# A causal-attention and FFN layer on eight cores: a fourth x1 buffer, and new ranks for TensorE's jobs

## The chip, the cores and the metric

One Trainium2 chip, eight cores, each with its own copy of the same program and two of the sixteen sequences; the cores exchange nothing. The metric is the device time of the slowest core in microseconds.

## The reference

x is (16, 2048, 1024) in f32. The layer has two residual steps:

```
x = x + layernorm(attn(layernorm(x)))
x = x + layernorm(ffn(layernorm(x)))
```

`attn` projects to 16 query heads and 4 key and value heads of 64, turns queries and keys by rotary angles, takes the causal softmax of q k / 8 over 2048 positions, and multiplies the result by Wo (1024x1024). `ffn` is one 1024x1024 product, whose matrix is built from four small tensors (a complex product of two tensor-train factors). No layernorm has a scale or shift.

## The kernel before

**Tiles.** A core has two sequences of 2048 rows, cut into 16 tiles of 128 rows each: tiles g = 0 to 31. Tile g attends to the key blocks of its own sequence up to itself, so its attention grows with i = g mod 16: 2(i+1) "units" of one 128x1024 exponential each, 544 in all. The products with weights are the same for every tile: three jobs of projections ("qkv": keys and values together, and two halves of the queries), two of the output matrix ("wo") and two of the FFN ("ffn"), each 128x512 out of a sum over 1024 rows of weights.

**One tile's way.** SyncE loads x (L1457) into one of five x buffers. VectorE takes its statistics (L943), GpSimd makes the rstd and writes x normalised in bf16 (`xb`, L1310), SyncE transposes it by DMA (L1465), TensorE runs the three projections (L770). VectorE multiplies by the cosine and sine tables (L1048, L1050), GpSimd combines them (`rot`, L1337), SyncE transposes k and q (L1476, L1481). ScalarE squares q and k (L1236, L1240), TensorE transposes the norms (`nt`, L860), and VectorE and GpSimd derive from them a bias for the exponential (L1059 to L1081). Then come the scores (L877), the exponential on ScalarE (L1263), the mask of the diagonal block (L1345) and the product with v (L899). VectorE divides (L1091, L1100) into `ctxs`, SyncE transposes it (L1489), TensorE runs wo (L770), VectorE adds the bias into an x1 buffer `x1f` (L1113) and, after a layernorm's statistics, makes x1 there (L1139), which releases the x buffer. GpSimd writes x1 normalised (`x1b`, L1427), SyncE transposes it (L1499), TensorE runs ffn, VectorE copies it out (`fo`, L1166) and makes x2 in the x1 buffer (L1203), GpSimd adds the shift (`y`, L1420), SyncE stores y (L1510), and the x1 buffer is free.

**Rings.** Five x buffers: load g waits for x1 of tile g-5. `X1_BUFS` = 3 x1 buffers: the first step that writes x1f of tile g (`we`, L1111 to L1113) waits for the store of y of tile g-3. Three `qt` buffers: k and q of tile g are transposed only after the scores of tile g-3. `xb`, `xt`, `rot`, `ctxs`, `ctxt`, `x1b` and `x1t` have two.

**Who fixes the order.** Each engine runs a list written out before the program is built. `plan()` makes the five lists by playing the kernel through with costs of its own (216 ns for a full 128x512 matmul, 219 for a pair of halves, 1014 for an exponential, 3300 for a transpose by DMA), and each engine then runs its list strictly in order, with a semaphore wait wherever an input is not certain. For VectorE, GpSimd and SyncE a fixed rank per kind of step decides among those that are ready. On TensorE scores and products with v come as their inputs and banks allow, and the jobs of projections, wo and ffn fill the rest. Which of these jobs is begun is decided in `next_job`: of those whose inputs are ready, the one with the smallest sum of tile number and offset (`q` for projections, `w` for wo, `f` for ffn).

```
        for what, n_half, off in (("qkv", 3, kn["q"]), ("wo", 2, kn["w"]), ("ffn", 2, kn["f"])):
...
                prio = g + off + nb / n_half - (0.3 if nb else 0)
```

`job_inputs` says when an input is ready. For wo this holds the x1 ring too:

```
            return (("ctd", g), old("yo", g - X1_BUFS), old("we", g - 1, nb))
```

**Halves of the array.** A 64-row strip of weights uses half of the array's rows. In mode 64 TensorE runs two strips at once, one on the lower rows for one job and one on the upper rows for the same or another; a job needs 8 strips on each. A job that has finished its strips on one half waits ("parked") for the other. In mode 128 a job takes a full 128-row matmul, as the products with v do. A new job is begun on the upper rows while the lower rows work only if that lower job still has `early` strips to go:

```
                    not isinstance(pick.get(0), dict) or pick[0]["top"] - pick[0][0] >= kn["early"]):
```

In tiles with i < 5 (`SINGLE_UNTIL`) the scores use one pair of PSUM banks, and the jobs have two more; otherwise the scores have two pairs.

Of the kernel before, what the change touches and what calls it, by code (L numbers as in the profile page):

```python
# [21 lines left out]
EB_SLOTS = 24  # L22
X_BUFS = 5
QT_BUFS = 3
X1_BUFS = 3
DENSE_BANKS = 4
SINGLE_UNTIL = 5

# [57 lines left out]
def plan(knobs=None):  # L86


    kn = dict(look=500, early=1, full=1, q=0.0, w=1.6, f=2.8)
    kn.update(knobs or {})  # L90
    done = {}
    clock = {"PE": 0.0, "DVE": 0.0, "ACT": 0.0, "POOL": 0.0, "SP": 0.0}
# [15 lines left out]
    def old(name, g, *rest):  # L108
        return (name, g) + rest if g >= 0 else None

    def first_of_phase(g, j):
# [10 lines left out]
        "norm": ("DVE", 0, 345, 420, phases, lambda g, j: (("rec", g, j), old("ctd", g - 2))),  # L122
        "we": ("DVE", 1, 605, 690, halves, lambda g, nb: (("wo", g, nb), old("yo", g - X1_BUFS))),
        "fe": ("DVE", 1, 600, 690, halves[:2 * LAST], lambda g, nb: (("ffn", g, nb), old("x2", g - 1))),
# [105 lines left out]
    def job_inputs(what, g, nb):  # L230
        if what == "qkv":
            return (("xt", g), ("sub", nb))
        if what == "wo":
            return (("ctd", g), old("yo", g - X1_BUFS), old("we", g - 1, nb))
        return (("x1d", g), old("x2", g - 1), ("fsub", 3))
# [71 lines left out]
    while True:  # L307
# [58 lines left out]
        while clock["PE"] <= t:  # L366
# [101 lines left out]
            else:  # L468
                def begin():
                    job = next_job(t, free)  # L470
                    take(job, free[:1])
                    del free[:1]
                    pos[job[0]] += 1
                    return {"job": job, 0: 0, 64: 0, "top": 7, "begun": False}
# [3 lines left out]
                if act == "f":  # L478
                    if lane[0] is None:
                        lane[0] = begin()  # L480
                    w = lane[0]
# [8 lines left out]
                else:  # L490
# [4 lines left out]
                    for at_row in (0, 64):  # L495
                        if at_row not in pick:
                            continue
                        w, wait = pick[at_row], 0
                        if w == "new":
                            w = begin()  # L500
# [41 lines left out]
def build_nc():  # L542
# [14 lines left out]
    y_d = nc.dram_tensor("y", [NSEQ, T, D], F32, kind="ExternalOutput").ap()  # L557

    order, place, before, _ = plan()

    with contextlib.ExitStack() as st:
        def sb(name, shape, dt):
            return st.enter_context(nc.sbuf_tensor(name, shape, dt))
# [23 lines left out]
        ctxt = sb("ctxt", [128, 2 * D], BF16)  # L587
        x1f = [sb(f"x1f{k}", [128, D], F32) for k in range(X1_BUFS)]
        fo = sb("fo", [128, D], F32)
# [33 lines left out]
        def f32_of(job, lo=0, hi=512):  # L623
            ps, o = home(job)
            return ps[:, o + lo:o + hi]
# [15 lines left out]
        def sem(name):  # L641
            return st.enter_context(nc.semaphore(name))
# [9 lines left out]
        s_x1t = [sem(f"x1t_in{k}") for k in range(2)]  # L652
        s_y = [sem(f"y_out{k}") for k in range(X1_BUFS)]

# [251 lines left out]
        def _(v):  # L906
            upto = {}

            def unmet(semaphore, value):

                if upto.get(semaphore.name, 0) >= value:
                    return False
                upto[semaphore.name] = value
                return True
# [33 lines left out]
            for ev in order["DVE"]:  # L948
# [155 lines left out]
                elif name == "we":  # L1104
# [4 lines left out]
                    if unmet(s_bo, 16):  # L1109
                        v.wait_ge(s_bo, 16)  # L1110
                    if unmet(s_y[g % X1_BUFS], 16 * (g // X1_BUFS)):  # L1111
                        v.wait_ge(s_y[g % X1_BUFS], 16 * (g // X1_BUFS))
                    v.tensor_tensor(out=x1f[g % X1_BUFS][:, cs], in0=f32_of(("wo", g, nb)), in1=bob[:, cs],  # L1113
# [457 lines left out]
```

## Time and profile before

| what | value |
|---|---|
| median of 3 runs (lowest, highest) | 896.63 us (893.82, 898.43) |
| the profiled execution | 898.52 us |
| its span, slowest core (core 6); all cores | 897.0 us; 886.9 to 897.0 us |
| granted TensorE clock, mean of core 6 | 0.949 |
| busy: TensorE, ScalarE, VectorE, GpSimd | 790.5, 623.5, 587.2, 527.4 us |
| 544 exponentials (L1263) | 567.3 us, 1114 ns each |
| HBM read, written | 29.33 MB, 16.78 MB |

An engine's busy time is the union of its instructions. Matmuls are pipelined, so TensorE's busy time also holds the tails of the last one in each run. A row of the timeline merges instructions of one kind that follow each other: start, length, number, and in brackets the idle time before and what ended it. "SPq" is SyncE's queue of DMA issues.

### The profile page before, as it was taken

What the parts mean: (1) busy time and instruction counts of PE and PEld (TensorE: products, weight loads), DVE (VectorE), ACT (ScalarE), POOL (GpSimd) and SP (SyncE); (2) the same over time, 40 slices, a digit from 0 to 9 for tenths busy, and PEclk for the clock granted to TensorE, in tenths of its full rate; (3) what the DMA queues carried; (4) which work ended last, traced back from release to release, by engine and by line L of the source; (5) the groups of instructions that cost most, each with busy time, mean ns of one, the idle gap of its engine ahead of it and who ended that gap; (6) DMA issues with size and microseconds to landing.
All of it is one profiled execution on the core that took longest, in us unless ns stands there. A gap on an engine that the chain in (4) does not pass through costs nothing.

```text
span 897.0 us, 26920 instructions; the slowest of 8 cores (886.9 to 897.0 us)
## 1 busy us (share of the span) xinstructions
PE 790.5 (88%) x9023; PEld 421.9 (47%) x9078; DVE 587.2 (65%) x1352; ACT 623.5 (70%) x683; POOL 527.4 (59%) x752
## 2 busy tenths in 40 slices
PE   2399888989999999989899698999998999998885
PEld 2144444434544555545454344544645555554542
DVE  6778777797675766436468959778765766533533
ACT  2026448338998899899885342866988999988840
POOL 5487676678564756345366777769656655423212
PEclk9799899999999999989999999999999999977988
DMA  9954444445242442131334534345334332211101
GB/s 166 200 88 65 96 77 111 106 98 99 79 106 64 99 98 75 50 75 52 72 71 103 104 92 122 99 84 125 81 81 99 87 87 40 72 25 37 37 14 47
DMA packets 151173, 75.84 MB, mean 85 GB/s; under 512 B 137920, under 2 KB 141152, under 8 KB 151040
## 3 DMA queue, kind: packets, MB, share of 16 engines
q1 hardware_dynamic: 146304, 67.92, 33.1%
q0 software_dynamic: 4736, 6.21, 4.5%
q8 instruction: 76, 1.25, 0.6%
q14 instruction: 57, 0.47, 0.2%
HBM read 29.33 MB, written 16.78 MB: 51 GB/s over the span
## 4 chain that ended last, share of the span: by engine, by line
PE 51%; issue 13%; DVE 11%; POOL 9%; DMA 7%; ACT 7%; DVEq 1%; ACTq 0%; POOLq 0%; SPq 0%
PE dn_ps L770 28%; PE dn_ps L899 10%; PE s_ps L877 10%; ACT e_s L1263 5%; POOL rot L1337 4%; DMA wqkv_s<-wqkv 2%; DMA xf<-x 2%; DVE st L943 2%; DMA ctxt<-ctxs 1%; DVE pb L1050 1%; ACT sqs L1236 1%; PE s_ps L770 1%; DVE x1f L1139 1%; DVE pa L1048 1%; PE dn_ps L860 1%
## 5 line engine op out<-in xcount | busy, mean ns | idle before, releaser
L1263 ACT ACTIVATE e_s<-s_ps,cbias 128x1024 bf16<-128x1024 f32 x544 | 567.3, 1114 | 118.7 <-PE s_ps L877 116.8
L770 PE MATMUL dn_ps<-wqkv_s,xt_s 64*128 64x512 bf16 (+1 forms) x1298 | 257.5, 385 | 20.3 <-DVE wqkv_s L959 13.3
L877 PE MATMUL s_ps<-qt_s,kt_s 64*128 64x512 bf16 x1088 | 219.6, 395 | 12.0 <-ACT e_s L1263 10.6
L899 PEld LDWEIGHTS dn_ps<-v_s,e_s 128*128 128x128 bf16 x4244 | 153.9, 99 | 108.3 <-issue 105.8
L899 PE MATMUL dn_ps<-v_s,e_s 128*128 128x65 bf16 x4244 | 186.6, 196 | 15.5 <-ACT e_s L1263 9.5
L770 PE MATMUL dn_ps<-wffn_s,x1t 64*128 64x512 bf16 (+1 forms) x947 | 190.4, 397 | 4.4 <-DMA x1t<-x1b 2.0
L770 PE MATMUL dn_ps<-wo_s,ctxt 64*128 64x512 bf16 (+1 forms) x903 | 182.2, 389 | 8.5 <-DMA ctxt<-ctxs 5.3
L770 PEld LDWEIGHTS dn_ps<-wqkv_s,xt_s 64*128 64x128 bf16 (+1 forms) x1324 | 94.8, 96 | 90.0 <-issue 38.9
L1345 POOL TENSOR_SCALAR_AFFINE_SELECT e_s<-e_s 128x512 bf16<-128x512 bf16 x128 | 80.4, 652 | 58.5 <-ACT e_s L1263 58.2
L1337 POOL TENSOR_TENSOR rot<-pa,pb 128x256 bf16<-128x256 f32 (+1 forms) x96 | 73.2, 762 | 63.6 <-DVE pb L1050 62.8
L1236 ACT ACTIVATE sqs<-rot 128x1024 bf16<-128x1024 bf16 x32 | 33.7, 1054 | 109.0 <-POOL rot L1337 108.8
L877 PEld LDWEIGHTS s_ps<-qt_s,kt_s 64*128 64x128 bf16 x1088 | 61.7, 94 | 94.1 <-issue 75.3
L770 PEld LDWEIGHTS dn_ps<-wffn_s,x1t 64*128 64x128 bf16 (+1 forms) x958 | 70.4, 98 | 54.8 <-issue 21.4
L770 PEld LDWEIGHTS dn_ps<-wo_s,ctxt 64*128 64x128 bf16 (+1 forms) x917 | 69.1, 96 | 55.0 <-issue 21.8
L943 DVE BATCH_NORM_STATS2 st<-x1f 128x6 f32<-128x512 f32 x128 | 85.1, 682 | 2.8
L1166 DVE COPY fo<-dn_ps 128x512 f32<-128x512 f32 x61 | 41.0, 684 | 65.1 <-PE dn_ps L770 64.7
L1113 DVE TENSOR_TENSOR x1f<-dn_ps,bob 128x512 f32<-128x512 f32 x61 | 41.3, 686 | 52.2 <-PE dn_ps L770 51.7
L1337 POOL TENSOR_TENSOR rot<-pb,pa 128x256 bf16<-128x256 f32 (+1 forms) x96 | 74.5, 776 | 0.0
L1048 DVE TENSOR_TENSOR pa<-dn_ps,cos_s 128x512 f32<-128x512 f32 (+1 forms) x91 | 53.8, 591 | 19.4 <-PE dn_ps L770 18.6
L1382 POOL TENSOR_TENSOR rs<-ve,power 128x1 f32<-128x1 f32 x32 | 17.6, 550 | 70.1 <-DVE ve L946 70.1
L1139 DVE SCALAR_TENSOR_TENSOR x1f<-x1f,rs,xf 128x1024 f32<-128x1024 f32 x32 | 42.3, 1322 | 21.8 <-POOL rs L1368 21.6
L1050 DVE TENSOR_TENSOR pb<-dn_ps,sin_s 128x512 f32<-128x512 f32 (+1 forms) x91 | 53.6, 589 | 0.0
(100 smaller groups left out, 769.3 us busy)
## 6 DMA issues: line engine op xcount, KB each, us to landing
xf<-x SPq DMA_DIRECT2D x32, 512.0 KB, 3.7
y<-x1f SPq DMA_DIRECT2D x31, 512.0 KB, 2.8
wqkv_s<-wqkv POOLq DMA_DIRECT2D x6, 512.0 KB, 21.9
wo_s<-wo POOLq DMA_DIRECT2D x2, 1024.0 KB, 22.8
bob<-bo POOLq DMA_DIRECT2D x1, 512.0 KB, 13.0
y<-x1f SPq DMA_DIRECT2D x2, 256.0 KB, 2.1
ctxt<-ctxs SPq DMA_TRANSPOSE x31, 3.1
x1t<-x1b SPq DMA_TRANSPOSE x31, 3.1
```

The lines of the kernel that those rows point to most:

```text
L770: mm = t.matmul(f32_of(job), src, w[rows, m * width + nb * 512:m * width + (nb + 1) * 512], start=start, stop=stop, tile_position=(at, 0))
L877: mm = t.matmul(ps[:, o + 512 * b:o + 512 * b + 512], ktv[rows, H, kv_slot(g, blk)], qt[g % QT_BUFS][rows, 4 * H * 128:(4 * H + 4) * 128], ...
L899: mm = t.matmul(ps[:, o + h * 65:o + (h + 1) * 65], esb[:, es + h * 128:es + (h + 1) * 128], vsb[:, at:at + 65], start=(idx == 0 and h == ...
L943: v.bn_stats(out=dst[:, 6 * nb:6 * nb + 6], in_=src[:, 512 * nb:512 * nb + 512]).then_inc(out_sem, 1)
L1048: v.tensor_tensor(out=bass.AP(pa[q % 3], 0, [[512, 128], [64, w], [2, 32], [1, 2]]), in0=src, in1=bass.AP(cost, i * 32, [[512, 128], [0, w ...
L1050: v.tensor_tensor(out=bass.AP(pb[q % 3], 0, [[512, 128], [64, w], [2, 32], [1, 2]]), in0=src, in1=bass.AP(sint, i * 32, [[512, 128], [0, w ...
L1113: v.tensor_tensor(out=x1f[g % X1_BUFS][:, cs], in0=f32_of(("wo", g, nb)), in1=bob[:, cs], op=ALU.add).then_inc(v_we, 1)
L1139: v.scalar_tensor_tensor(out=x1f[g % X1_BUFS][:], in0=x1f[g % X1_BUFS][:], scalar=rs2[g % 2][:, 0:1], in1=xf[g % X_BUFS][:], op0=ALU.mult, ...
L1236: a.activation(out=sqs[:], in_=rot[g % 2][:, 0:1024], func=AF.Square, accum_out=qkp[g % 2][:, 0:1]).then_inc(a_sq, 1)
L1263: a.activation(out=bass.AP(esb, ea, [[E_WIDTH, 128], [eb - ea, 2], [1, 512]]), in_=bass.AP(ps, o, [[2048, 128], [512, 2], [1, 512]]), func ...
L1337: op = p.tensor_tensor(out=out, in0=in0, in1=in1, op=ALU.subtract)
L1345: p.affine_select(out=esb[:, es:es + 512], in_=esb[:, es:es + 512], pattern=[[0, 4], [1, 128]], compare_op=ALU.is_ge, fill=zero, base=0, c ...
```

## The change

`X1_BUFS` goes from 3 to 4. That adds one 128x1024 f32 buffer and one semaphore for stores, and every `X1_BUFS` in the conditions above, in the planner and on the engines, becomes 4. Three knobs of `plan` change: `early` from 1 to 4, `w` from 1.6 to 5.2, `f` from 2.8 to 7.2. The five lists are planned anew with them. No computation is changed.

```diff
-X1_BUFS = 3
+X1_BUFS = 4
...
-    kn = dict(look=500, early=1, full=1, q=0.0, w=1.6, f=2.8)
+    kn = dict(look=500, early=4, full=1, q=0.0, w=5.2, f=7.2)
```

## Rows read from the trace of the kernel before

**Rows 1.** Busy time by stage: us, PE, PEld, DVE, ACT, POOL, PEclk, DMA share, GB/s

```profile
65.00:218.00 153.00, 138.01 (x1396) 67.32 (x1404) 118.10 (x286) 89.42 (x104) 109.17 (x159) 0.96 0.46 96
218.00:462.00 244.00, 228.90 (x2841) 126.84 (x2857) 146.60 (x340) 218.26 (x232) 134.56 (x194) 0.97 0.33 76
462.00:625.00 163.00, 145.52 (x1569) 75.62 (x1576) 130.05 (x315) 88.59 (x101) 118.84 (x172) 0.97 0.43 100
625.00:864.00 239.00, 222.45 (x2748) 123.97 (x2756) 129.91 (x297) 217.31 (x228) 118.32 (x168) 0.94 0.28 64
```

**Rows 2.** Waits in 65 to 218 us: us in total, times, longest us

```profile
ACT e_s L1263 <- PE s_ps L877: 34.0, 32, 5.5
ACT sqs L1236 <- POOL rot L1337: 29.9, 5, 19.8
```

**Rows 3.** Waits in 462 to 625 us

```profile
ACT e_s L1263 <- PE s_ps L877: 39.0, 37, 5.8
ACT sqs L1236 <- POOL rot L1337: 31.1, 5, 11.6
```

**Rows 4.** ScalarE's timeline at tiles 7, 20 and 21: start us, us, instruction [idle before]

```profile
164.84 1.11 ACT L1263 ACTIVATE e_s<-s_ps,cbias 128x1024 bf16<-128x1024 f32 x1 [0.29 <-PE s_ps L877]
185.78 1.06 ACT L1236 ACTIVATE sqs<-rot 128x1024 bf16<-128x1024 bf16 x1 [19.83 <-POOL rot L1337]
...
196.54 5.31 ACT L1263 ACTIVATE e_s<-s_ps,cbias 128x1024 bf16<-128x1024 f32 x5
...
521.67 1.11 ACT L1263 ACTIVATE e_s<-s_ps,cbias 128x1024 bf16<-128x1024 f32 x1 [5.82 <-PE s_ps L877]
...
539.40 1.11 ACT L1263 ACTIVATE e_s<-s_ps,cbias 128x1024 bf16<-128x1024 f32 x1 [0.83 <-PE s_ps L877]
...
559.42 2.10 ACT L1263 ACTIVATE e_s<-s_ps,cbias 128x1024 bf16<-128x1024 f32 x2
```

**Rows 5.** SyncE's queue, its timeline: DMA issues at tiles 7 and 18

```profile
133.84 0.35 SPq L1510 DMA_DIRECT2D y<-x1f  x1
135.73 1.57 SPq L1465 DMA_TRANSPOSE xt_s<-xb  x1
...
490.40 1.24 SPq L1489 DMA_TRANSPOSE ctxt<-ctxs  x1
...
523.28 6.36 SPq L1510 DMA_DIRECT2D y<-x1f  x2
...
538.89 0.34 SPq L1458 DMA_DIRECT2D xf<-x  x1
```

**Rows 6.** DMA issues of the page, median us from issue to landing

```profile
ctxt<-ctxs SPq DMA_TRANSPOSE x31, 3.1
```

**Rows 7.** TensorE's timeline, 136 to 158 us

```profile
136.97 0.41 PE L770 MATMUL dn_ps<-wo_s,ctxt 64*128 64x512 bf16 x2
...
157.12 0.37 PE L770 MATMUL dn_ps<-wqkv_s,xt_s 64*128 64x512 bf16 x1
```

**Rows 8.** TensorE's timeline, 507 to 550 us

```profile
507.66 1.67 PE L770 MATMUL dn_ps<-wqkv_s,xt_s 128*128 128x512 bf16 x7 [0.16 <-issue]
516.10 0.66 PE L860 MATMUL dn_ps<-eyef,qkp 128*128 128x128 f32 x2 [6.76 <-ACT sqs L1240]
...
523.16 1.36 PE L770 MATMUL dn_ps<-wqkv_s,xt_s 64*128 64x512 bf16 x10
...
528.04 0.38 PE L770 MATMUL dn_ps<-wo_s,ctxt 64*128 64x512 bf16 x1
...
542.97 7.06 PE L770 MATMUL dn_ps<-wqkv_s,xt_s 128*128 128x512 bf16 x49
```

**Rows 9.** Waits of SyncE's queue, whole span

```profile
SPq L1509 <- POOL x1f L1420: 126.0, 22, 19.2
```

**Rows 10.** Lines L1400 and L1352: duration ns min/median/max, first and last start us

```profile
L1400 POOL TENSOR_SCALAR rs<-rs,mv x32: 260/1348/1365, 88.8 to 877.4; 128x1 f32<-128x1 f32 x32
...
L1352 POOL TENSOR_SCALAR rs<-rs,mv x32: 258/264/1713, 10.5 to 739.7; 128x1 f32<-128x1 f32 x32
```

## The prediction

> **What bounds the kernel now.** I read the busy time by stage first. I cut the span where ScalarE's sequence of exponentials changes its character: before tile 0's first exponential (0 to 65 us), the short tiles of sequence one (65 to 218), its long tiles (218 to 462), the short and the long tiles of sequence two (462 to 625, 625 to 864), and the end. The reader is to see two regimes [rows 1]. In the long stretches ScalarE is busy 218.3 of 244 and 217.3 of 239 us: a long tile has up to 32 exponentials of 1.1 us, and they set the pace. In the short stretches ScalarE works only 89.4 of 153 and 88.6 of 163 us, while TensorE shows 138.0 and 145.5 us and VectorE 118.1 and 130.1. Nothing is full there; time is lost in waits.
>
> Then I read the waits of the short stretches. In both, the largest of ScalarE are for scores and for the rotated projections: 34.0 and 29.9 us in the first [rows 2], 39.0 and 31.1 in the second [rows 3]. ScalarE's timeline shows where. After tile 6's last exponential (ends at 165.95) it waits 19.83 us for tile 7's rotation and starts tile 7's exponentials at 196.54: a hole of 30.6 us. The same before tile 21 (540.5 to 559.4: 18.9) [rows 4]; other holes are smaller.
>
> Why are the projections late? Two causes, and the change aims at one each. **Rank.** Tile 7's x was ready transposed at about 139 (issued 135.73 [rows 5]; these transposes land after some 3.1 us [rows 6]), but TensorE ran wo 3 from 136.97 on, then ffn 2, wo 4, and the first projection of tile 7 only at 157.12 [rows 7]. By the weights of before wo 3 ranks at 3+1.6, projection 7 at 7. The same at 528: wo 18, ffn 16 and wo 19 come between projection 21's first third (523.16) and its rest (542.97) [rows 8]. **Ring.** Tile 18's attention output was transposed by the issue at 490.40, yet wo 18 starts at 528.04, just after the store of y 15 issued at 523.28 (tile 18 takes tile 15's x1 buffer); meanwhile TensorE stands idle 6.76 us before 516.10, waiting for ScalarE's squares. x1 of tile 18 then releases the x buffer for load 23, issued at 538.89 [rows 5, 8]. At tile 3 the gate was y 0: its store is issued at 133.84, and wo 3 starts at 136.97 [rows 5, 7].
>
> **The change part by part.**
>
> The fourth x1 buffer adds no instruction: 128x1024 f32 more memory, a fourth store semaphore and one wait on it at the end, which overlaps the last stores. It lets wo g wait for y g-4. Wo 18 can run when its context lands, about 493.5, as y 14 is long out: up to 34 us earlier, so load 23 is up to 30 us earlier. Wo 19 then waits for y 15 and no more for y 16, whose store is the second of the pair at 523.28: at most 6 us. Wo 3 is released when its context lands.
>
> Rank. New weights: wo at g+5.2, ffn at g+7.2. Five x buffers tie load g to x1 of g-5, so a projection is never more than 4 tiles ahead of wo: a ready projection now always wins. Between wo and ffn, ffn won from 2 tiles behind; now the two are level at 2 and ffn wins from 3. That lets ffn lag one tile more, which the ring now allows. Tile 7's three projections cost 3 jobs x 8 pairs x 0.215 us = 5.2 us (the ten matmuls from 523.16 on, five pairs, take 1.36 us, the last one's 0.38 among them [rows 8]: some 0.22 a pair); started at 139 and interleaved with scores, they are done near 149 instead of 162 to 183, and its exponentials can follow tile 6's. Every queue is planned anew from the same weights: SyncE's loads, transposes and stores and GpSimd's steps move with their producers, none is added or removed. SyncE waited 126.0 us for y in 22 waits [rows 9], so a y one tile later can hold what stands behind its store in that queue, transposes among them. Bounds: nothing, if the plan's times hold, and one such wait more in each short stretch with the projections' transposes behind it, 126.0/22 = 5.7 us, 11 for both; I take nothing, and keep the other end for a rival.
>
> The holes. Of 30.6+18.9 = 49.5 us, the squares of tiles 7 and 21 must stay on ScalarE (1.06 us for the larger one [rows 4], some 2 us a tile, an estimate): about 45 us is the ceiling of these two. The wait before tile 20 (its first exponential at 521.67) stays: load 20 hangs on x1 15, at the end of the long stretch, whose gate the fourth buffer does not touch.
>
> TensorE's supply is the tighter limit. Its idle time in the short stretches is 153-138.0 = 15.0 and 163-145.5 = 17.5 us. Bounds: none of it to be had (busy is partly modelled) or all; without a nearer row I take half, **-16 us**. The extra lag moves one tile's ffn and wo out of each short stretch: 4 jobs x 8 x 0.215 = 6.9 us, 14 for both. It comes back in the long stretches, where TensorE has 15 and 16.5 us idle, most of it in short gaps; I let half come back: **-7 us** (bounds 0 and -14). At the end, a wo or ffn left over can stand before tile 31's wo: 0 to 3.5 us, I take **+2**. What comes after the last exponential is tile 31's own chain, which the change leaves. The cost of the new rank: wo g stands behind projections, so x1 g and load g+5 come later, up to 5.2 us for each turn of five tiles, two turns that count: 0 to 10.4, I take **+5**.
>
> `early` 4 in place of 1: the upper half of the array starts a new job only while the lower one has 4 strips left; otherwise the rest goes as full matmuls, or alone. Nothing in the trace shows it alone. The nearest row is the 0.16 us of idle at a change from half to full matmuls before 507.66 [rows 8]: two more per short tile is 16 x 0.32 = 5 us; one lone half step less per tile, 0.215, is -3.5 us. I take 0.
>
> Sum: -16-7+2+5 = **-16 us**. The profiled execution took 898.52 us, its span 897.0, so 882.5. That execution stands 1.9 us over the median of 896.63; against the median it is 880.6, and I say **881**.
>
> One thing speaks against packing the short stretches. Of GpSimd's 128x1 steps, the one at L1400 takes 1348 ns in the median but 260 at its shortest, and the same operation at L1352 takes 264 with a maximum of 1713 [rows 10]. L1400 comes right behind the step that also releases VectorE's x1, so the two start together. A step of POOL can be held by 1.1 us. The Trainium skill, "SBUF — State Buffer", section "SBUF: two separate sides", says why: a VectorE instruction with two inputs in SBUF and a GpSimd instruction that reads SBUF shut each other out for a whole instruction; this trace agrees, with those 1348 ns against 260.
>
> **The rivals.**
>
> *Holes close in full.* The busy share hides room, and ScalarE sets the pace from tile 7 on. All 32.5 us of TensorE's idle and -7 against 896.6 give 857; with +2 and +5 it is 864; I say 860. For it: the two holes alone are 49.5 us. Against: TensorE would have to be busy without a gap. Chance 0.10.
>
> *The change doesn't do what it says.* Jobs rarely are ready together, so the weights seldom decide, and what is regained is the 6.76 us of TensorE's idle ahead of 516.10 that wo 18 can fill: 896.6-7 = 889.6. Against: at 136.97 and at 528.04 the weights decided [rows 7, 8]. Chance 0.13.
>
> *TensorE is the bound.* 90% busy is all it can do there, and what is deferred comes back in the long stretches. Gain 0: 897. Chance 0.10.
>
> *GpSimd's holds move onto the chain.* With VectorE and GpSimd packed closer, the 1.1 us holds that now fall on L1400, off the path, fall on the steps ahead of a projection (x normalised, rotation). Two of them a tile in 16 short tiles is 35 us; half on the path, +17 on 881 is 898. The rule of the Trainium skill named above would make this the outcome; the trace so far shows such holds mostly on a step off the path. Chance 0.04.
>
> *Slower: the x loop.* The other side. Wo g waits behind a projection, so x1 g and load g+5 are late, and five tiles later TensorE has no projection to run. Its place is the start of each short stretch, wo 15 and load 20 above all, and its price 5.2 us for the projections plus 3.5 for an ffn that the lag lets stand before wo: 8.7 us a turn, three turns 26 in place of the 5, and 6 for SyncE's held stores (half of the other end above): -16-7+2+26+6 = +11, near 908. It decides when wo, once ready, waits over about 8 us more than before while loads are late. For it: loads hang on x1 throughout. Against: in the long stretches projections are tens of us ahead. Chance 0.13.
>
> **How the numbers follow.** Forecast 0.50; full 0.10; little effect 0.13; bound 0.10; holds 0.04; slower 0.13. A measurement of this kernel can tell about 0.5%, 4.5 us, from no change. Faster by more is 0.50+0.10+0.13 = 0.73, within it 0.10+0.04 = 0.14, slower 0.13. The range 864 to 898 leaves out the slower case and half of the full one, 0.18; its upper end takes in the bounds where TensorE's idle time cannot be had.
>
> **What would show it.** Right: the hole before tile 7's exponentials under 12 us, projection 7 ahead of wo 4; wo 18 running before 510 and load 23 before 525; both short stretches shorter by 8 to 15 us, the long ones within 4 us of theirs. Wrong: tile 20's first exponential no earlier than 521.67 although tile 8's came earlier; or the short stretches gain and the long ones, 244 and 239 us now, give it back with ScalarE less busy in them; or the time from the last exponential to the end grows.

## The result, and the profile after

The changed kernel takes 864.08 us (median of 4 runs, 862.12 to 867.04) against 897.22 for the one before (four runs here, three in the table of the kernel before). The ratio is 0.9639, 95% interval 0.9601 to 0.9678: some 33 us faster. The forecast was 881, 16 us faster: direction and main place were right, and the forecast gain was half of the measured one. Two lines of its page, with the slowest core now core 2:

```profile
span 865.4 us, 27004 instructions; the slowest of 8 cores (851.7 to 865.4 us)
...
PE 767.5 (89%) x9067; PEld 417.9 (48%) x9112; DVE 587.8 (68%) x1352; ACT 622.8 (72%) x683; POOL 504.2 (58%) x752
```

I compare core 6 in both, the slowest of before: its span goes from 897.0 to 856.0 us. Its busy time by stage after the change (columns as in [rows 1]), cut at the same events: first exponential of tile 0, of tile 8, last of tile 15, first of tile 24, last of tile 31.

```profile
65.00:185.00 120.00, 110.90 (x1211) 58.50 (x1209) 90.86 (x227) 86.65 (x101) 81.26 (x124) 0.97 0.46 89
185.00:431.00 246.00, 238.26 (x3021) 133.25 (x3015) 162.88 (x376) 221.49 (x241) 141.08 (x214) 0.99 0.37 84
431.00:585.00 154.00, 138.58 (x1509) 76.43 (x1508) 122.19 (x299) 86.45 (x97) 107.44 (x161) 0.96 0.48 104
585.00:825.00 240.00, 227.75 (x2901) 125.30 (x2898) 148.54 (x337) 217.56 (x229) 126.34 (x192) 0.99 0.34 73
825.00:856.00 31.00, 20.08 (x159) 9.94 (x156) 14.77 (x29) 1.33 (x2) 8.14 (x12) 0.95 0.09 35
```

Against [rows 1] the first short stretch went from 153 to 120 us, the second from 163 to 154, the long ones from 244 to 246 and from 239 to 240, the end from 33 to 31. TensorE's busy time in the first short stretch fell from 138.0 to 110.9 us, and rose from 228.9 to 238.3 in the long one behind it. But in its first 120 us TensorE was just as busy before:

```profile
65.00:185.00 120.00, 109.27 (x1103) 53.51 (x1108) 91.83 (x226) 67.61 (x76) 82.67 (x121) 0.94 0.45 90
```

109.3 against 110.9 us for TensorE, 91.8 against 90.9 for VectorE; ScalarE 67.6 against 86.7. In the same time TensorE did more of what feeds exponentials, and less of what does not. The writes of ffn's output (L1166, two for a tile) say which work waited: before, in the first three stages,

```profile
65.00:218.00 153.00, 8.01 (x12) 0.96 0.46 96
218.00:462.00 244.00, 10.72 (x16) 0.97 0.33 76
462.00:625.00 163.00, 9.37 (x14) 0.97 0.43 100
```

and after:

```profile
65.00:185.00 120.00, 4.10 (x6) 0.97 0.46 89
185.00:431.00 246.00, 12.99 (x19) 0.99 0.37 84
431.00:585.00 154.00, 10.04 (x15) 0.96 0.48 104
```

Six in place of twelve: three tiles of ffn left the first short stretch, not one. The second one kept its ffn (15 writes, 14 before): about as much came into it from the stretch ahead as left it.

Tile 7 is where the stretch was lost before. Its x is now issued for the transpose at 132.96, and TensorE starts its projections at 137.01, with nothing of wo or ffn between the rows shown here (a part of them):

```profile
136.77 0.40 PE L860 MATMUL dn_ps<-eyef,qkp 128*128 128x128 f32 x2 [1.55 <-ACT sqs L1240]
137.01 0.92 PE L770 MATMUL dn_ps<-wqkv_s,xt_s 128*128 128x512 bf16 x4
...
142.94 1.05 PE L770 MATMUL dn_ps<-wqkv_s,xt_s 64*128 64x512 bf16 x8
...
144.01 1.06 PE L770 MATMUL dn_ps<-wqkv_s,xt_s 64*128 64x512 bf16 x8
```

and ScalarE goes from tile 6's exponentials straight into tile 7's, inside one merged row; tile 8's squares follow at 173.01:

```profile
159.59 11.18 ACT L1263 ACTIVATE e_s<-s_ps,cbias 128x1024 bf16<-128x1024 f32 x11 [0.92 <-PE s_ps L877]
170.97 2.15 ACT L1263 ACTIVATE e_s<-s_ps,cbias 128x1024 bf16<-128x1024 f32 x2 [0.20 <-PE s_ps L877]
173.01 1.05 ACT L1236 ACTIVATE sqs<-rot 128x1024 bf16<-128x1024 bf16 x1
```

The hole of 30.6 us [rows 4] is gone.

The second sequence is another matter. The hole before tile 21 shrank from 18.9 to 7.3 us on core 6 and the one before tile 20 from 17.3 to 7.3, but a new one of 21.4 us stands before tile 19, where it was 2.5. ScalarE ends tile 18 with the first row and begins tile 19 with the last:

```profile
455.78 1.11 ACT L1263 ACTIVATE e_s<-s_ps,cbias 128x1024 bf16<-128x1024 f32 x1 [0.83 <-PE s_ps L877]
470.02 1.06 ACT L1236 ACTIVATE sqs<-rot 128x1024 bf16<-128x1024 bf16 x1 [13.12 <-POOL rot L1337]
...
478.32 1.11 ACT L1263 ACTIVATE e_s<-s_ps,cbias 128x1024 bf16<-128x1024 f32 x1 [6.56 <-PE s_ps L877]
```

Load 19 hangs on x1 of tile 14, and that on wo 14, whose two jobs VectorE takes 19 us apart (411.73 and 430.88). The load is issued right behind x1:

```profile
411.73 0.69 DVE L1113 TENSOR_TENSOR x1f<-dn_ps,bob 128x512 f32<-128x512 f32 x1 [1.78 <-PE dn_ps L770]
...
430.88 0.68 DVE L1113 TENSOR_TENSOR x1f<-dn_ps,bob 128x512 f32<-128x512 f32 x1
...
434.82 1.28 DVE L1139 SCALAR_TENSOR_TENSOR x1f<-x1f,rs,xf 128x1024 f32<-128x1024 f32 x1
```

```profile
436.18 0.34 SPq L1458 DMA_DIRECT2D xf<-x  x1
```

Between the two jobs TensorE runs projections and ffn. Before, VectorE took the same two jobs at 440.18 and 440.79. All eight cores show it: 19.1 to 19.2 us between the jobs, and holes of 21.4 to 22.7 us.

**A way to add up.** All 544 exponentials run on ScalarE in order. So a core's span is the time to the first one, plus for each tile the time from its first to its last exponential, plus the holes between tiles, plus what follows the last one. I took these four from ScalarE's timeline of each core; the means over the eight cores (us):

| kernel | to first | sum of the 32 tiles' exponentials | holes to tile 15 | holes from tile 16 on | end |
|---|---|---|---|---|---|
| before | 64.8 | 700.7 | 34.7 | 58.9 | 33.1 |
| after | 64.8 | 711.3 | 9.7 | 40.3 | 31.4 |

The holes lost 43.5 us in all and the tiles themselves gave 10.6 back. That TensorE, fuller in the long stretches, serves each exponential a little later would explain the second number, and is not shown by itself.

### The profile page after: what moved, and what is told of

Same layout as the page of the kernel before. It is cut to its first block, busy times and chain, and to the rows that moved or that the text cites. A ratio compares the mean times of both kernels' runs of the same rounds, so it can differ in the third digit from the quotient of the medians.

```text
span 865.4 us, 27004 instructions; the slowest of 8 cores (851.7 to 865.4 us)
## 1 busy us (share of the span) xinstructions
PE 767.5 (89%) x9067; PEld 417.9 (48%) x9112; DVE 587.8 (68%) x1352; ACT 622.8 (72%) x683; POOL 504.2 (58%) x752
## 4 chain that ended last, share of the span: by engine, by line
PE 54%; DMA 11%; issue 11%; POOL 9%; DVE 8%; ACT 4%; SPq 1%; DVEq 0%; POOLq 0%; ACTq 0%
PE dn_ps L770 31%; PE dn_ps L899 11%; PE s_ps L877 11%; DMA xt_s<-xb 5%; ACT e_s L1263 4%; POOL rot L1337 3%; DMA wqkv_s<-wqkv 3%; DMA ctxt<-ctxs 2%; DMA xf<-x 2%; DVE x1f L1139 1%; DVE st L943 1%; PE dn_ps L860 1%; POOL xb L1310 1%; PE s_ps L770 1%; DVE pb L1050 1%
## 5 line engine op out<-in xcount | busy, mean ns | idle before, releaser
L770 PE MATMUL dn_ps<-wqkv_s,xt_s 64*128 64x512 bf16 (+1 forms) x1354 | 250.2, 384 | 26.8 <-DVE wqkv_s L959 12.2
L877 PE MATMUL s_ps<-qt_s,kt_s 64*128 64x512 bf16 x1088 | 213.9, 385 | 7.1 <-ACT e_s L1263 5.7
L770 PE MATMUL dn_ps<-wo_s,ctxt 64*128 64x512 bf16 (+1 forms) x894 | 198.0, 392 | 8.6 <-DMA ctxt<-ctxs 5.0
L770 PE MATMUL dn_ps<-wffn_s,x1t 64*128 64x512 bf16 (+1 forms) x930 | 203.7, 385 | 1.7 <-issue 0.6
L899 PE MATMUL dn_ps<-v_s,e_s 128*128 128x65 bf16 x4316 | 181.6, 194 | 17.5 <-ACT e_s L1263 6.5
L1345 POOL TENSOR_SCALAR_AFFINE_SELECT e_s<-e_s 128x512 bf16<-128x512 bf16 x128 | 83.8, 678 | 54.7 <-ACT e_s L1263 54.5
L770 PEld LDWEIGHTS dn_ps<-wo_s,ctxt 64*128 64x128 bf16 (+1 forms) x904 | 71.6, 97 | 54.6 <-issue 19.3
L1166 DVE COPY fo<-dn_ps 128x512 f32<-128x512 f32 x61 | 41.3, 684 | 57.6 <-PE dn_ps L770 57.4
L1048 DVE TENSOR_TENSOR pa<-dn_ps,cos_s 128x512 f32<-128x512 f32 (+1 forms) x91 | 54.2, 595 | 31.8 <-PE dn_ps L770 31.4
L1337 POOL TENSOR_TENSOR rot<-pb,pa 128x256 bf16<-128x256 f32 (+1 forms) x96 | 72.5, 756 | 0.0
L1113 DVE TENSOR_TENSOR x1f<-dn_ps,bob 128x512 f32<-128x512 f32 x60 | 40.7, 685 | 41.8 <-PE dn_ps L770 41.4
L1139 DVE SCALAR_TENSOR_TENSOR x1f<-x1f,rs,xf 128x1024 f32<-128x1024 f32 x32 | 44.4, 1386 | 21.4 <-POOL rs L1368 21.1
```

The costliest lines, as they stand in the source:

```text
L770: mm = t.matmul(f32_of(job), src, w[rows, m * width + nb * 512:m * width + (nb + 1) * 512], start=start, stop=stop, tile_position=(at, 0))
L877: mm = t.matmul(ps[:, o + 512 * b:o + 512 * b + 512], ktv[rows, H, kv_slot(g, blk)], qt[g % QT_BUFS][rows, 4 * H * 128:(4 * H + 4) * 128], ...
L899: mm = t.matmul(ps[:, o + h * 65:o + (h + 1) * 65], esb[:, es + h * 128:es + (h + 1) * 128], vsb[:, at:at + 65], start=(idx == 0 and h == ...
L1048: v.tensor_tensor(out=bass.AP(pa[q % 3], 0, [[512, 128], [64, w], [2, 32], [1, 2]]), in0=src, in1=bass.AP(cost, i * 32, [[512, 128], [0, w ...
L1139: v.scalar_tensor_tensor(out=x1f[g % X1_BUFS][:], in0=x1f[g % X1_BUFS][:], scalar=rs2[g % 2][:, 0:1], in1=xf[g % X_BUFS][:], op0=ALU.mult, ...
L1166: v.tensor_copy(out=fo[:, 512 * nb:512 * nb + 512], in_=f32_of(("ffn", g, nb))).then_inc(v_fe, 1)
```

## The experiments

Three edits make the change, so I first ran their combinations. "Short 1, long 1, short 2, long 2, end" are the stages above, means over the eight cores. All runs are timed against the kernel before on the same chip.

| label | x1 buffers | w | f | early | ratio (95% interval) | short 1 | long 1 | short 2 | long 2 | end |
|---|---|---|---|---|---|---|---|---|---|---|
| before | 3 | 1.6 | 2.8 | 1 | 1 | 151.9 | 241.2 | 162.8 | 238.5 | 33.1 |
| ring_only | 4 | 1.6 | 2.8 | 1 | 0.9997 (0.9970, 1.0025) | 146.6 | 241.3 | 159.9 | 244.9 | 31.4 |
| ranks_only | 3 | 5.2 | 7.2 | 1 | 1.0072 (1.0048, 1.0096) | 121.2 | 271.2 | 149.5 | 257.9 | 32.4 |
| ring_ranks | 4 | 5.2 | 7.2 | 1 | 0.9966 (0.9948, 0.9984) | 120.2 | 267.5 | 152.5 | 245.5 | 38.4 |
| early_only | 3 | 1.6 | 2.8 | 4 | 1.0356 (1.0328, 1.0383) | 134.2 | 272.9 | 174.5 | 244.4 | 31.6 |
| ring_early | 4 | 1.6 | 2.8 | 4 | 1.0221 (1.0194, 1.0248) | 149.1 | 244.3 | 151.3 | 267.7 | 33.2 |
| ranks_early_no_ring | 3 | 5.2 | 7.2 | 4 | 0.9801 (0.9774, 0.9828) | 133.4 | 242.9 | 157.4 | 244.8 | 32.5 |
| after | 4 | 5.2 | 7.2 | 4 | 0.9639 (0.9601, 0.9678) | 120.1 | 245.7 | 155.3 | 240.1 | 31.4 |
| no_ffn_rank | 4 | 5.2 | 2.8 | 4 | 0.9958 (0.9925, 0.9992) | 152.2 | 240.4 | 162.0 | 238.7 | 31.5 |
| no_wo_rank | 4 | 1.6 | 7.2 | 4 | 0.9596 (0.9561, 0.9631) | 124.0 | 245.6 | 146.2 | 241.6 | 32.3 |
| ffn_rank_ring | 4 | 1.6 | 7.2 | 1 | 0.9871 (0.9834, 0.9907) | 129.8 | 248.6 | 156.5 | 247.4 | 31.4 |
| ffn_rank_no_ring | 3 | 1.6 | 7.2 | 4 | 1.0054 (1.0022, 1.0086) | 128.9 | 258.1 | 148.4 | 258.1 | 33.5 |
| change_f82 | 4 | 5.2 | 8.2 | 4 | 0.9987 (0.9967, 1.0006) | 129.9 | 241.4 | 157.4 | 246.8 | 48.6 |
| ffn_f82 | 4 | 1.6 | 8.2 | 4 | 0.9609 (0.9572, 0.9646) | 124.8 | 244.6 | 146.3 | 243.1 | 32.7 |

In all fourteen kernels at least one hole of 15 to 31 us (mean of the cores) stands before tile 18, 19 or 20: none of these edits cures the start of the second sequence.

Theory A was that ranks and ring are needed together and `early` is worth nothing; theory B that the ring held the loads; C that the ranks alone carry the gain; D that `early` does.

**ring_only.** Before, with one line:

```diff
-X1_BUFS = 3
+X1_BUFS = 4
```

> Of the change, only the fourth x1 buffer. Theory A (the ranks and the ring are needed together: the weights of before keep wo and ffn ahead of the projections, so the fourth buffer only takes away the idle time ahead of wo 18): 886 to 893 us, and the hole before tile 7's exponentials stays over 20 us. Theory B (the ring is what held wo, and so the loads): under 880 us, with load 23 issued before 525.

895.54 us, no difference. Yet the ring did locally what had been worked out: wo 18 starts at 495.06 where it started at 528.04, and load 23 is issued at 505.05 where it was 538.89 [rows 5, 8]. Wo 19 needs the buffer of tile 15, whose y is stored at 526.66; then ffn 17, at 19.8 ahead of it by rank, still goes first. TensorE's rows for wo 18, ffn 17 and wo 19, then SyncE's (core 6):

```profile
495.06 0.39 PE L770 MATMUL dn_ps<-wo_s,ctxt 64*128 64x512 bf16 x1
...
533.14 0.38 PE L770 MATMUL dn_ps<-wffn_s,x1t 64*128 64x512 bf16 x1
...
538.49 1.89 PE L770 MATMUL dn_ps<-wo_s,ctxt 64*128 64x512 bf16 x16
```

```profile
505.05 0.33 SPq L1458 DMA_DIRECT2D xf<-x  x1
...
526.66 0.34 SPq L1510 DMA_DIRECT2D y<-x1f  x1
```

The 34 us did not reach ScalarE. Wo 19 ranks at 20.6 and goes ahead of the rest of projection 21, which with two `xt` buffers holds the transpose of tile 23's x until 549.36; tile 23's exponentials start at 599.5, within the first row here, as they did before (599.2). Theory B fails: here an early load is worth nothing, as the rank then holds the projection. Theory A has the hole before tile 7 right (24.6 us on core 6), but not the time: 895.54 lies above its 886 to 893.

```profile
549.36 1.23 SPq L1465 DMA_TRANSPOSE xt_s<-xb  x1
```

```profile
598.48 2.12 ACT L1263 ACTIVATE e_s<-s_ps,cbias 128x1024 bf16<-128x1024 f32 x2 [1.21 <-PE s_ps L877]
```

**ranks_only and ring_ranks.** The offsets alone, with three and with four buffers:

```diff
-    kn = dict(look=500, early=1, full=1, q=0.0, w=1.6, f=2.8)
+    kn = dict(look=500, early=1, full=1, q=0.0, w=5.2, f=7.2)
```

> Only the new ranks, with three x1 buffers and early 1. Theory A (ffn must lag by more tiles than three buffers allow): between 885 and 902 us; tile 7's projections run early and its hole closes, but wo is then held by the ring and later tiles pay. Theory C (the ranks alone carry the gain): under 875 us.

> Fourth buffer and new ranks, early left at 1. Theory A and B: early is worth within 4 us, so 862 to 870 us. Theory D (the halves of the array matter: early 4 is worth much): 875 us or more.

903.39 and 895.13 us. Theory C is out; A gave 885 to 902 for the first and 862 to 870 for the second, so it misses the first by a little and the second by 25 us. The second falls on theory D's side, that `early` is worth much. Both have the whole gain of the first short stretch, 121.2 and 120.2 us, and both lose it in the long one behind: 271.2 and 267.5 us against 241.2. In ring_ranks the loss on core 6 is one hole of 16.7 us before tile 9 and waits in the tiles' exponentials. Its chain reads backward. ScalarE ends tile 8 at 206.55 and begins tile 9 at 223.24:

```profile
200.33 6.22 ACT L1263 ACTIVATE e_s<-s_ps,cbias 128x1024 bf16<-128x1024 f32 x6 [0.35 <-PE s_ps L877]
215.01 1.06 ACT L1236 ACTIVATE sqs<-rot 128x1024 bf16<-128x1024 bf16 x1 [8.46 <-POOL rot L1337]
...
223.24 2.12 ACT L1263 ACTIVATE e_s<-s_ps,cbias 128x1024 bf16<-128x1024 f32 x2 [6.47 <-PE s_ps L877]
```

Load 9 is issued only at 182.08 (165.72 in the changed kernel), behind x1 of tile 4 at 180.72, and that behind wo 4, whose two jobs VectorE takes at 158.83 and, 17.5 us later, at 176.36:

```profile
158.83 0.69 DVE L1113 TENSOR_TENSOR x1f<-dn_ps,bob 128x512 f32<-128x512 f32 x1 [1.76 <-PE dn_ps L770]
...
176.36 0.69 DVE L1113 TENSOR_TENSOR x1f<-dn_ps,bob 128x512 f32<-128x512 f32 x1 [1.69 <-PE dn_ps L770]
...
180.72 1.28 DVE L1139 SCALAR_TENSOR_TENSOR x1f<-x1f,rs,xf 128x1024 f32<-128x1024 f32 x1
```

Between them TensorE runs projections for the most part, 164.76 for instance; wo 4's second job begins at 169.56:

```profile
164.76 1.10 PE L770 MATMUL dn_ps<-wqkv_s,xt_s 64*128 64x512 bf16 x8
...
169.56 0.38 PE L770 MATMUL dn_ps<-wo_s,ctxt 64*128 64x512 bf16 x1
```

This is the x loop of the slower rival, with the place (a wo behind projections while a load hangs on it) and the price of one turn, 17 us where 8.7 had been worked out. In the changed kernel VectorE takes the same two jobs at 155.47 and 160.31; there the loop turns at wo 14 instead, as shown above.

**ranks_early_no_ring.** The changed kernel with three buffers:

```diff
-X1_BUFS = 4
+X1_BUFS = 3
```

> The change without the fourth buffer. Theory A: the lag of ffn is held at three tiles, so less work leaves the first short stretch; 880 to 892 us. Theory C (ranks carry it): under 872 us.

879.19 us, just under the 880 to 892 of theory A and over the 872 of theory C. With three buffers the first short stretch is 133.4 us instead of 120.1: that fits a ring that caps how far ffn may lag.

**ring_early and early_only.** `early=4` with the offsets of before; ring_early is the changed kernel with

```diff
-    kn = dict(look=500, early=4, full=1, q=0.0, w=5.2, f=7.2)
+    kn = dict(look=500, early=4, full=1, q=0.0, w=1.6, f=2.8)
```

and early_only the kernel before with

```diff
-    kn = dict(look=500, early=1, full=1, q=0.0, w=1.6, f=2.8)
+    kn = dict(look=500, early=4, full=1, q=0.0, w=1.6, f=2.8)
```

> Fourth buffer and early 4, the ranks of before. Theory A: no ranks, little gain: 885 to 898 us, first short stretch (tile 0's to tile 8's first exponential, 153 us before, 120 after) over 145 us. Theory D (early carries it): under 875 us.

> Only early 4. Theory A: within 5 us of before, 892 to 902 us. Theory D: 880 us or less.

917.11 and 928.69 us: 2.2% and 3.6% slower. Neither A nor D gave this: `early` costs 20 to 32 us with the old offsets and gives 24 to 31 with the new ones (903.39 to 879.19 with three buffers, 895.13 to 864.08 with four). Each new list has its holes elsewhere: early_only has its largest of the first sequence before tiles 7 and 9 (15.0 and 23.9 us on core 6), ring_early before tile 8 (21.0).

**no_ffn_rank and no_wo_rank.** The change with one of the two offsets put back:

```diff
-    kn = dict(look=500, early=4, full=1, q=0.0, w=5.2, f=7.2)
+    kn = dict(look=500, early=4, full=1, q=0.0, w=5.2, f=2.8)
...
-    kn = dict(look=500, early=4, full=1, q=0.0, w=5.2, f=7.2)
+    kn = dict(look=500, early=4, full=1, q=0.0, w=1.6, f=7.2)
```

> The change with the ffn offset left at 2.8 and wo's at 5.2, so ffn goes ahead of wo always and ahead of projections less than 3 tiles in front. If the lag of ffn is what empties the short stretches: 880 us or more, first short stretch over 135 us. If it is wo that had to step back: under 872 us.

> The change with wo's offset left at 1.6 and ffn's at 7.2. If the lag of ffn carries the gain: 864 to 873 us, first short stretch under 130 us. If wo had to step back too: 880 us or more, with the hole before tile 7 over 15 us.

Without ffn's step back the gain is gone (first short stretch 152.2 us): tile 7's hole closes, and one of 29.4 us opens before tile 8 (core 6). Without wo's it is all there: 859.90 us, ratio 0.9596, a little under the 864 to 873 expected. That is the fastest median of the study, though its interval overlaps the changed kernel's. In it VectorE takes the two jobs of wo 14 one right behind the other (from 418.90), and the hole before tile 19 is 0.8 us; but one of 22.0 stands before tile 20. So with the ring and `early` at 4 the gain needs ffn's step back, and not wo's: nothing waits for ffn but its own x1 buffer, while loads wait for wo.

**ffn_rank_ring and ffn_rank_no_ring.** Against no_wo_rank, the first has `early` 1, the second three buffers. Theory E says that ffn must step back and wo must not. Theory F says that the landscape is rough: small steps of a knob give lists of very different worth, and one good list was hit.

```diff
-    kn = dict(look=500, early=4, full=1, q=0.0, w=1.6, f=7.2)
+    kn = dict(look=500, early=1, full=1, q=0.0, w=1.6, f=7.2)
...
-X1_BUFS = 4
+X1_BUFS = 3
```

> Fourth buffer and ffn's offset 7.2; wo's stays 1.6 and early 1. Theory E (ffn must step back, wo must not, as loads hang on it; where the ranks without early 4 lost 27 us in the long tiles it was wo's second job behind projections): 862 to 872 us, with the holes before tiles 8 to 11 under 8 us in sum. Theory F (early 4 is needed in itself, or one plan in a rough landscape was hit): 880 us or more.

> Ffn's offset 7.2, early 4, wo's offset 1.6, three buffers. If the fourth buffer's worth is the tile by which ffn may lag: 872 to 885 us against 860 with it. If it is worth nothing here either: within 5 us of 860.

885.26 and 903.72 us. The ring is worth 44 us here and 15 in the change itself, by the medians. The second run was expected at 872 to 885 us if the buffer's worth is one tile of lag, so neither case that was set out holds: three buffers with this rank lose the whole gain. That the fourth buffer serves as ffn's lag fits, but why it is worth three times as much with wo ahead is not shown. `early` is worth 25 us even with wo ahead, so wo's new rank, and with it the x loop, is not needed for `early` to matter; theory E fails in that point.

**change_f82 and ffn_f82.** One step more for ffn's offset, with wo's at 5.2 and at 1.6:

```diff
-    kn = dict(look=500, early=4, full=1, q=0.0, w=5.2, f=7.2)
+    kn = dict(look=500, early=4, full=1, q=0.0, w=5.2, f=8.2)
...
-    kn = dict(look=500, early=4, full=1, q=0.0, w=1.6, f=7.2)
+    kn = dict(look=500, early=4, full=1, q=0.0, w=1.6, f=8.2)
```

> The change with ffn's offset 8.2 in place of 7.2: one tile more of lag is allowed by the rank, though the ring does not allow it. Theory E (the gain follows from which kind steps back): within 5 us of 864. Theory F (a rough landscape): off by 10 us or more, with new holes in other tiles.

> The same step with wo's offset at 1.6: Theory E: within 5 us of 860. Theory F: off by 8 us or more.

895.69 us: with wo's offset at 5.2 one step of ffn's takes the whole gain. Of 31 us, 17 are at the end, where two more tiles of ffn stand behind the last exponential. TensorE's last rows of change_f82 (core 2), then of the changed kernel (core 6):

```profile
852.21 3.61 PE L770 MATMUL dn_ps<-wo_s,ctxt 128*128 128x512 bf16 x16 [1.04 <-DVE ctxt L988]
...
863.00 4.26 PE L770 MATMUL dn_ps<-wffn_s,x1t 128*128 128x512 bf16 x19
875.50 1.01 PE L845 MATMUL dn_ps<-eyeb,x1b 128*128 128x128 bf16 x8 [8.24 <-POOL x1b L1427]
...
877.59 7.62 PE L770 MATMUL dn_ps<-wffn_s,x1t 128*128 128x512 bf16 x29
```

```profile
831.04 3.61 PE L770 MATMUL dn_ps<-wo_s,ctxt 128*128 128x512 bf16 x16 [1.05 <-DVE ctxt L988]
...
843.86 0.61 PE L845 MATMUL dn_ps<-eyeb,x1b 128*128 128x128 bf16 x8 [1.86 <-POOL x1b L1427]
...
845.41 3.61 PE L770 MATMUL dn_ps<-wffn_s,x1t 128*128 128x512 bf16 x16 [0.30 <-DVE x1t L996]
```

19 and 29 full matmuls of ffn at 863.00 and 877.59, 48 in all or three tiles, where the changed kernel has 16, one tile. Tile 31's x1 also comes later, and TensorE stands idle 8.24 us before 875.50 for it, where it was 1.86. With wo's offset at 1.6 the same step gives 861.94, but that says little: its holes stand before the same tiles and are within 0.4 us of the same size on core 6, as if the list were nearly the same, which fits a lag of ffn that the ring ends before the offset does. Theory F holds for the change's own setting.

## Why the prediction was right, and where it was not

**The number: near the edge.** The forecast of 881 was 17 us too high, and 864.08 lies at the very lower end of the range, 864 to 898; the four runs go from 862.12 to 867.04. The nearest of the stated cases is the rival "holes close in full", 860, or 864 with its +2 and +5. Its condition did not occur: TensorE was to be busy without a gap, and on core 6 it is still idle 9.1 of 120 and 15.4 of 154 us in the short stretches (15.0 and 17.5 before). So that time was reached in another way.

**Holes and their cause: right in the first sequence, in part in the second.** ScalarE's holes in the short stretches were the loss, tile 7's was the largest, and it closed with the projections going ahead. The criterion was a hole before tile 7 under 12 us; none is left there. The hole before tile 21 shrank too, but the one that stays at the start of the second sequence was read too simply: "the wait before tile 20 stays" became 21.4 us before tile 19 and 7.3 before tile 20. Tile 20's first exponential comes at 504.30, 73.3 us after the long stretch's end, where it was 59.3. The forecast gave 8 to 15 us to each short stretch; they gave 33 and 9 on core 6. The long ones stayed within 2.1 us there, and the end did not grow (27.6 us of ScalarE's last wait where it was 29.28).

**The work that leaves the short stretches: mis-sized, and the largest miss of the sum.** The sum had two terms here: half of TensorE's idle time, -16 us, and "one tile's ffn and wo", 6.9 us a stretch, of which half comes back. On core 6 the idle time gave 5.9 and 2.1 us, half of its term. TensorE's busy time fell by 27.1 us in the first stretch and by 6.9 in the second, 34 us in place of 14. In the first it is three tiles of ffn, and besides three writes of wo (L1113, 14 before and 11 after) and the projections of one tile: twelve jobs, 20.6 us at 1.72 each (8 pairs of 0.215); the rest is not assigned. What counts is which work TensorE does while busy: in its first 120 us the two kernels have it busy for the same time. The new offsets let ffn lag as far as four buffers do: in the first sequence VectorE writes tile 4's x1f at 155.47, when tile 1's ffn is not yet out (156.08). Once the lag stands, about as much ffn comes into a stretch as leaves it, which is why the second one kept its ffn. The first stretch gave 31.8 us (mean of the cores), the second 7.5.

**What comes back: the number right, in part by luck.** I let 7 us return; the long stretches grew by 4.5 and 1.6 us. But twice as much work was deferred as the term assumed. On core 6 TensorE's busy time rose by 9.4 and 5.3 us in the long stretches, and most of that fell into idle time.

**`early` at nothing: wrong.** It was bounded by -3.5 and +5 from the idle time of a change of mode. The runs show 31 us between ring_ranks and the changed kernel, and 20 to 32 us of the other sign with the old offsets. The bound priced a strip, and missed that a knob which decides what is begun re-orders the list behind it. That the sum came out on the right side rests on this term being favourable, and that was luck: with `early` at 1 the same ranks and ring give 0.3%.

**Small terms.** The end was put at +2 us and went from 33.1 to 31.4. The price of a pair was read as some 0.22 us; the cited row gives 0.245, (1.36 - 0.38)/4, and three jobs 5.9 us in place of 5.2, which changes nothing above.

**The ring's own part: its steps right, its worth wrong.** With the ring alone wo 18 and load 23 came 33 and 34 us earlier, about as worked out, and ring_only gained nothing where the rival "little effect" had 7 us. In the changed kernel the stated signs are met (VectorE takes wo 18 at 500.73, load 23 is issued at 510.91), but only because all of the second sequence starts earlier: load 23 comes 79.9 us after the long stretch's end, where it was 76.5.

**Wo's new rank.** It was put at a cost of 5 us. No_wo_rank is 4 us faster than the change by the medians (859.90 and 864.08), which the intervals (0.9561 to 0.9631, 0.9601 to 0.9678) do not separate. Where wo's second job is caught behind projections, a hole of 17 to 22 us follows five tiles later.

**The rivals.** The slower one did not set the time, but its mechanism is in the changed kernel: wo 14 caught behind projections and ffn, load 19 late, and 21.4 us of hole before tile 19, where 8.7 us had been worked out for a turn. It is also what ring_ranks shows at tile 9. "TensorE is the bound" and "the change doesn't do what it says" are out, with 33 us gained. GpSimd's holds did not move onto the steps ahead of a projection: x normalised (L1310) takes 40.5 us in all, where it was 40.4. At L1400 most of them vanished (core 6, columns as in [rows 10]):

```profile
L1400 POOL TENSOR_SCALAR rs<-rs,mv x32: 258/265/1348, 88.8 to 837.8; 128x1 f32<-128x1 f32 x32
```

A median of 265 ns where it was 1348. Before, 28 of the 32 ran beside VectorE's x1 (L1139) and took over 1 us; now 5 do, and the other 27 take some 0.27 us. The rule of the Trainium skill on the shared port ("SBUF — State Buffer", "SBUF: two separate sides") has the two instructions shut each other out, and these rows agree. In neither trace is any instruction seen to wait for L1400, so this gave the time nothing directly.

**Open.** Why `early` 4 helps with the new offsets and hurts with the old is not settled. One turn of the x loop explains 17 of the 26 us that ring_ranks loses in its first long stretch; the rest lies in holes and waits that differ from list to list. Nor did a run separate how much of the change's 33 us is the rule and how much the luck of one list: change_f82 says that at wo's 5.2 it can be all of it.

## What to carry to other kernels

Where one engine's sequence sets the end, ask of each job on the busy engine beside it who waits for it. Jobs that only free a buffer can lag as far as that buffer's ring allows, so try the rank and the ring together, as neither was worth much alone here. Jobs on which loads hang gained nothing by stepping back, and in two kernels a hole of 17 to 22 us could be followed back to such a job. Ask too where a lag is built up: it empties that stretch alone, and later ones get about as much as they give. And where one knob re-plans a whole order, try its neighbours before believing its effect: one step of one offset changed this kernel by 31 us.

## What was not expected of the hardware

The granted clock rose with the change, from a mean of 0.949 to 0.976 on core 6; in the long stretch before the end it went from 0.94 to 0.99 [rows 1]. Of its two levels, 2.4 and 1.2 GHz, the lower one took less of the span in every stage but the second short one (0.97 before, 0.96 after). From the rounded means, an estimate: in that long stretch some 29 us at half rate before and 5 after. The stretch did not get shorter by it (239 and 240 us), but TensorE put 5.3 us more busy time into it. So the clock may be part of why the deferred work came back so cheaply; no run separates that.
